# Joining the loop passes of the attentions and standing their fp32 products in one block every other turn

## The edit

In `attention` the loop over passes is unrolled into one pass over all groups; the value products of two key tiles stand together in every second turn; ST and SMAX rings stay as they are, and e_st has one slot more (3 for a0, 4 for a2) or three more (5 for a1). In a1 GpSimd adds the exponentials of two key tiles for five pairs of the 13 key tiles, and the ones product runs on the sum. In layer 3 the copy by ScalarE goes; VectorE reduces each half by itself and then the two results.

```diff
-    E_SLOTS = 3 if beside else 2
+    paired = own_sum and not beside
+    E_SLOTS = 5 if paired else 4 if beside else 3
+    SUM_PAIRS = (KT - 3) // 2 if paired else 0
+    SUM_LAG = 4
-    Q_SLOTS = 4
-    STEPS = 2 * TB
-    more = groups > 2
-    PIECES = {1: {2: 0}, 2: {2: 0, 3: 1}, 3: {1: 0, 2: 1, 3: 2}}[taken]
+    Q_SLOTS = 3 if wide else 4
+    STEPS = groups * TB
+    VALUES_AFTER = 2
-    ahead_of = range(1, STEPS + (1 if more else 0))
+    ahead_of = range(1, STEPS)
...
-        with nc.Fori(0, groups // 2) as i, phase(
+        with phase(
...
+            if paired:
+                @block.gpsimd
+                def _(pool):
+                    for s in range(STEPS):
+                        for m in range(SUM_PAIRS):
+                            n, t = s * SUM_PAIRS + m, s * KT + 2 * m
+                            pool.wait_ge(exp_done, scores_before(s, 2 * m + 1, HG))
+                            if n >= 2:
+                                pool.wait_ge(pair_summed, n - 1)
+                            pool.tensor_tensor(e_pair[:, n % 2, :, :], e_st[:, t % E_SLOTS, :, :],
+                                               e_st[:, (t + 1) % E_SLOTS, :, :], ALU.add).then_inc(pair_added, 1)
...
+                def pair_sum(s, m):
+
+                    n = s * SUM_PAIRS + m
+                    pe.wait_ge(pair_added, n + 1)
+                    for j in range(HG):
+                        last = pe.matmul(C.ps[32 * j:32 * j + 32, SUM, :], C.ones32[:, :], e_pair[:, n % 2, j, :], start=m == 0,
+                                         stop=False)
+                    last.then_inc(pair_summed, 1)
...
                         for j in range(HG):
                             scores(s, kt, j)
                             next_one = maximum_tile(s, next_one, ahead)
-                            if j in PIECES and kt:
-                                values(s, kt - 1, PIECES[j])
-                            elif j in PIECES and s:
-                                values(s - 1, KT - 1, PIECES[j])
+                            if j == VALUES_AFTER and kt % 2 == 0:
+                                key_tiles = [(s, kt - 2), (s, kt - 1)] if kt else [(s - 1, KT - 1)] if s else []
+                                for at, tile_of_keys in key_tiles:
+                                    for n in range(taken):
+                                        values(at, tile_of_keys, n)
+                                if 0 <= kt - SUM_LAG < 2 * SUM_PAIRS:
+                                    pair_sum(s, (kt - SUM_LAG) // 2)
...
-                    dve.wait_ge(s_psum, 2 * (u + 1))
-                    dve.wait_ge(copied, apart_before(u) + 1)
-                    dve.tensor_tensor(m_pairs[0:kw], half_unit(u, 1), first_half[0:kw], ALU.max).then_inc(pairs_max, 1)
+                    for half in range(2):
+                        dve.wait_ge(s_psum, 2 * u + half + 1)
+                        dve.tensor_reduce(m_half[0:kw, half, :], half_unit(u, half).rearrange("p h q -> p q h"), AX.X,
+                                          ALU.max).then_inc(half_max, 1)
+                    halves[0] += 2
+                    dve.wait_ge(half_max, halves[0])
                     if u >= 2:
                         dve.wait_ge(less_max, 2 * (u - 1))
-                    dve.wait_ge(pairs_max, apart_before(u) + 1)
-                    dve.tensor_reduce(m, m_pairs[0:kw].rearrange("p h q -> p q h"), AX.X, ALU.max).then_inc(max_done, 1)
+                    dve.tensor_reduce(m, m_half[0:kw].rearrange("p a q -> p q a"), AX.X, ALU.max).then_inc(max_done, 1)
```

More of the change, by code:

```diff
@@ L896, in attention @@
     SPREAD_AFTER = {0: {}, 1: {0: 1}, 2: {0: 7, 1: 9}}[spreads]
-    TILES_A_TURN = HG + len({3, *PIECES})
+    TILES_A_TURN = HG + 2
     STORES = {16: HG, 32: 1, 64: 2}[dh]
-    ahead_of = range(1, STEPS + (1 if more else 0))
+    ahead_of = range(1, STEPS)
     def tiles_in(s):
@@ L941, in attention @@
         acc = sb("acc", [P, HG, TW]) if beside else None
+        e_pair = sb("e_pair", [P, 2, HG, TW]) if paired else None
         mx_part = sb("mx_part", [P, UNITS, KC])
@@ L1116, in _, with group_loaded @@
                 cut_maxima(dve, 0, 0, smax_done, m_step, mT_ready, mrow_ready, m_out, later_done)
-        with nc.Fori(0, groups // 2) as i, phase(
-                nc, "kv1_in", "kv0_in", "q_in0", "q_in1", "q_in2", "q_in3", "m_out", "m_in", "smax_ready", "smax_done",
+        with phase(
+                nc, "kv0_in", "kv1_in", "q_in0", "q_in1", "q_in2", "q_in3", "m_out", "m_in", "smax_ready", "smax_done",
                 "m_step", "mT_ready", "mrow_ready", "st_ready", "exp_done", "pv_done", "o_ready", "spread", "norm_step",
-                "later_done", "out_done", "acc_pool", "acc_dve", "sum_done") as (
-                block, kv1_in, kv0_in, q_in0, q_in1, q_in2, q_in3, m_out, m_in, smax_ready, smax_done,
+                "later_done", "out_done", "acc_pool", "acc_dve", "sum_done", "pair_added", "pair_summed") as (
+                block, kv0_in, kv1_in, q_in0, q_in1, q_in2, q_in3, m_out, m_in, smax_ready, smax_done,
                 m_step, mT_ready, mrow_ready, st_ready, exp_done, pv_done, o_ready, spread, norm_step,
-                later_done, out_done, acc_pool, acc_dve, sum_done):
+                later_done, out_done, acc_pool, acc_dve, sum_done, pair_added, pair_summed):
             q_in = (q_in0, q_in1, q_in2, q_in3)
+            kv_in = (kv0_in, kv1_in)
             def group(s):
-                if s < STEPS:
-                    return i * 2 + s // TB
-                return (groups - 2) - i * 2
+                return s // TB
+            def group_loaded(g):
+                return 16 * (n_prod + 1) * (g // 2 if g % 2 == 0 else g // 2 + 1)
             def accumulated(s, kt):
@@ L1155, in _, with pairs_added @@
                             accumulate(pool, s, kt, slice(0, POOL_HEADS), acc_pool)
+            if paired:
[9 more added lines that the diff above has]
+                                               e_st[:, (t + 1) % E_SLOTS, :, :], ALU.add).then_inc(pair_added, 1)
+            def pairs_added(t):
+                s, kt = divmod(t, KT)
+                return s * SUM_PAIRS + min(kt // 2 + 1, SUM_PAIRS)
             def loaded_q(s):
@@ L1172, in store @@
                         for j in range(HG):
-                            at = (s // TB) * HG * dh + j * dh
-                            sp.dma_start(out[at:at + dh, bass.ds(i, 1), t].rearrange("p a t -> p (a t)"),
-                                         on[32 * j:32 * j + dh, 0, :]).then_inc(out_done, 16)
+                            at = (g % 2) * HG * dh + j * dh
+                            sp.dma_start(out[at:at + dh, g // 2, t], on[32 * j:32 * j + dh, 0, :]).then_inc(out_done, 16)
                     elif dh == 32:
-                        sp.dma_start(out[:, bass.ds(g, 1), t].rearrange("p a t -> p (a t)"), on[:, 0, :]).then_inc(out_done, 16)
+                        sp.dma_start(out[:, g, t], on[:, 0, :]).then_inc(out_done, 16)
                     else:
@@ L1184, in _ @@
                 for s in range(STEPS):
-                    if s + 2 < STEPS + (2 if more else 0):
-                        if s >= 3:
-                            sp.wait_ge(st_ready, (s - 2) * KT * HG)
+                    if s + 2 < STEPS:
+                        if s + 2 >= Q_SLOTS:
+                            sp.wait_ge(st_ready, (s + 3 - Q_SLOTS) * KT * HG)
                         load_q(sp, s + 2, group(s + 2), q_in[(s + 2) % Q_SLOTS])
[L1189 to L1194, removed]
+                    ahead = group(s) + 1
+                    if s and s % TB == 0 and ahead < groups:
+                        sp.wait_ge(st_ready, s * KT * HG)
+                        load_k(sp, ahead % 2, ahead, kv_in[ahead % 2])
+                        sp.wait_ge(pv_done, s * KT)
+                        load_v(sp, ahead % 2, ahead, kv_in[ahead % 2])
                     if s + 1 in ahead_of:
@@ L1200, in _ @@
                 sp.wait_ge(out_done, 16 * STORES * STEPS)
[L1201 to L1205, removed]
             @block.tensor
@@ L1218, in scores @@
                         r = rows[ch] + (3 if ch == m_chunk else 0)
-                        last = pe.matmul(to, k_st[0:r, s // TB, ch, j, ks], q_st[0:r, s % Q_SLOTS, ch, j, :], start=ch == 0,
+                        last = pe.matmul(to, k_st[0:r, s // TB % 2, ch, j, ks], q_st[0:r, s % Q_SLOTS, ch, j, :], start=ch == 0,
                                          stop=ch == m_chunk)
@@ L1232, in values @@
                     e = e_st[0:kw, (s * KT + kt) % E_SLOTS]
-                    v = v_st[0:kw, s // TB, kt]
+                    v = v_st[0:kw, s // TB % 2, kt]
                     flags = {"start": kt == 0, "stop": kt == KT - 1}
@@ L1239, in values @@
                     if n == pv_banks:
+                        if kt < 2 * SUM_PAIRS:
+                            return
                         for j in range(HG):
```

(39 more changed lines are left out.)

## What the kernel has to compute

```python
def _L0_xattn_ref(q, k, v, v_mask, ...):      # 16 heads of 16, causal and padding masks
    probs = softmax(q_h @ k_h.T / sqrt(16) - masks, axis=-1); out = probs @ v_h
def _L1_xattn_ref(tgt, memory, ...):          # its cross-attention: 8 heads of 32
    a = softmax(qh @ kh.T / sqrt(32), axis=-1); ca = a @ vh
def _L2_xattn_ref(queries, keys, values, ...):# 16 heads of 64
    a = softmax(Q @ K.T, axis=-1); O = a @ V
def _L3_xattn_ref(q, k, v, ...):              # 16 heads of 16, softmax over the heads
    attn = softmax(qh @ kh.T / sqrt(16), axis=1); heads = attn @ vh
```

## Where the time went without the edit

| what | value |
|---|---|
| median of 3 runs | 5399.21 us (5395.94 to 5402.92) |
| profiled execution: its own time / its span | 5393.45 us / 5391.7 us |
| busy in the span: PE, DVE, ACT, POOL | 4371.7, 3653.6, 2269.0, 1736.9 us |
| a0, first pass (8 steps), 144 to 512 us | PE 336.03, DVE 299.25, ACT 273.18, POOL 0.00; clock 0.97 |
| a0, between passes, 512 to 532 us | PE 6.62, DVE 4.57, ACT 4.87; clock 0.59 |
| a0, second pass, 532 to 888 us | PE 328.15, DVE 291.76, ACT 269.06; clock 0.98 |
| a1, one pass (8 steps), 1391 to 1795 us | PE 403.52, DVE 272.74, ACT 267.60, POOL 0.00; clock 0.99 |
| a2, first pass, 2468 to 2990 us | PE 519.25, DVE 397.36, ACT 275.09, POOL 329.58; clock 0.99 |
| a2, second pass, 3030 to 3546 us | PE 513.24, DVE 390.54, ACT 270.15, POOL 331.94; clock 1.00 |
| layer 3, 4091 to 5303 us | PE 834.34, DVE 1174.36, ACT 480.92, POOL 997.90; clock 0.83 |

### One profiled run, no edit

One profiled execution on the slowest core, in us unless ns is written; L12 is line 12 of the kernel. 1 busy time (PEld: TensorE's weight loads), 2 busy tenths in 40 slices (PEclk: granted clock), 3 DMA queues, 4 the chain that ended last, 5 costly groups with the idle time before them and its releaser, 6 DMA issues. The chain is left out here.

```text
span 5391.7 us, 70743 instructions
## 1 busy us (share of the span) xinstructions
PE 4371.7 (81%) x26366; PEld 1851.5 (34%) x26378; DVE 3653.6 (68%) x5134; ACT 2269.0 (42%) x3417; POOL 1736.9 (32%) x1087
## 2 busy tenths in 40 slices
PE   6897996637899888798999899977996667666675
PEld 2332332313222336432222222234443444444443
DVE  7786887564777221247777677742227999999995
ACT  1776774302466412343555455521113344334442
POOL 0000000010000000004666566620005888888882
PEclk8998998869899999898999999988997888888887
DMA  3111010002100002233020202035001000000000
GB/s 128 28 29 30 13 29 25 0 0 60 41 16 8 22 5 100 90 144 80 21 51 21 52 21 51 21 131 88 14 2 35 6 9 9 8 9 6 9 6 19
DMA packets 200114, 193.55 MB, mean 36 GB/s; under 512 B 67785, under 2 KB 171681, under 8 KB 199156
## 3 DMA queue, kind: packets, MB, share of 16 engines
q1 hardware_dynamic: 195636, 180.92, 12.8%
q10 hardware_dynamic: 4160, 8.39, 0.4%
HBM read 122.71 MB, written 59.89 MB: 34 GB/s over the span
## 5 line engine op out<-in xcount | busy, mean ns | idle before, releaser
L1352 ACT ACTIVATE a2e_st<-ps,fp_cols 128x512 f32<-128x512 f32 (+1 forms) x832 | 533.8, 685 | 468.2 <-PE ps L1219 467.8
L1148 POOL TENSOR_TENSOR a2acc<-a2acc,a2e_st 128x1536 f32<-128x1536 f32 (+1 forms) x176 | 619.8, 3521 | 264.6 <-ACT a2e_st L1352 262.6
L1013 DVE TENSOR_REDUCE a2mx_part<-ps 128x1 f32<-128x512 f32 x1088 | 587.2, 569 | 173.3 <-PE ps L995 172.1
L2446 ACT ACTIVATE e_heads<-ps 128x1024 f32<-128x1024 f32 (+1 forms) x416 | 403.0, 1020 | 668.3 <-PE ps L2395 668.3
L2497 POOL TENSOR_TENSOR sum_a<-e_heads 128x1024 f32<-128x1024 f32 (+1 forms) x208 | 489.9, 2355 | 540.2 <-ACT e_heads L2446 539.8
L2501 POOL TENSOR_TENSOR sum_a<-sum_a 128x512 f32<-128x512 f32 (+5 forms) x624 | 508.8, 815 | 48.9
L1219 PE MATMUL ps<-a2q_st,a2k_st 128*128 128x512 f16 (+3 forms) x1664 | 484.1, 383 | 14.6 <-issue 9.5
L1013 DVE TENSOR_REDUCE a0mx_part<-ps 128x1 f32<-128x512 f32 (+1 forms) x816 | 424.5, 565 | 99.4 <-PE ps L995 95.8
L2480 DVE TENSOR_TENSOR e_heads<-e_heads,ps 128x2048 f32<-128x2048 f32 (+1 forms) x208 | 475.7, 2287 | 7.1
L2384 PE MATMUL ps<-q_heads,k_heads 96*128 96x128 bf16 (+1 forms) x3328 | 312.2, 252 | 192.5 <-ACT e_heads L2446 177.7
L1244 PE MATMUL ps<-a2e_st,a2v_st 128*64 128x512 f32 (+1 forms) x1664 | 450.2, 620 | 0.0
(11 more groups left out here) (379 smaller groups left out, 6710.0 us busy)
## 6 DMA issues: line engine op xcount, KB each, us to landing
w<-in_L_ffn_w SPq DMA_DIRECT2D x16, 1024.0 KB, 7.4
a2q_st<-scr_q SPq DMA_DIRECT2D x51, 256.0 KB, 4.6
a2k_st<-scr_k SPq DMA_DIRECT2D x12, 800.5 KB, 11.1
a2v_st<-scr_v SPq DMA_DIRECT2D x5, 1664.0 KB, 16.2
scr_k<-k_part SPq DMA_DIRECT2D x32, 256.0 KB, 2.4
scr_q<-q_part SPq DMA_DIRECT2D x32, 256.0 KB, 2.4
scr_o<-a2on SPq DMA_DIRECT2D x32, 256.0 KB, 2.2
attended<-scr_o ACTq DMA_DIRECT2D x4, 2048.0 KB, 23.3
```

The costliest lines, as they stand in the source:

```text
L1013: last = dve.tensor_reduce(to, src, AX.X, ALU.max)
L1148: eng.tensor_tensor(a, first, e_st[0:kw, t % E_SLOTS, heads_, :], ALU.add).then_inc(mine, 1)
L1352: last = act.activation(to, src, ACT.Exp, scale=exp_scale[0:kw, :])
L2446: act.activation(e_st[0:kw, u % E_SLOTS, HP * half:HP * half + HP, :], half_unit(u, half), ACT.Exp).then_inc(exp_done, 1)
```

## A guess before measuring

The prediction took TensorE as full in a1 and a2 and 91% busy in a0, and VectorE as full in layer 3. Savings of 73 + 70 + 10 - 15 + 40 + 20 + 19 = 217 us gave 5182 us, range 5125 to 5250.

## Timing with the edit

New time over old: 1.0186, so slower.

The kernel became slower: 5497.29 us (median of 4 runs, 5494.51 to 5501.28) against 5397.57 us before on the same chip, a ratio of 1.0186 with a 95% interval of 1.017 to 1.0203. The profiled execution took 5501.28 us with a span of 5499.6 us.

What follows compares the result with a forecast made beforehand.

Steps and rivals of the forecast that it cites:

- a joined block saves TensorE 0.24 us: fp32 products: a lone block costs 1.10 us, one inside a run 0.86, so each block that joins saves about 0.24 us.
- 73 us off a2, 36 off a1 and 10 off a0: Joined fp32 blocks: 19 x 0.24 x 16 steps in a2, 19 x 0.24 x 8 in a1, 23 counted as 10 in a0.
- Bursts cost some of the rest as well; I take off 15 in a1 and a2: a1 and a2: a deduction of 15 us from the summed gain for the cost of bursts.
- the saving of 23: a0: 6 x 0.24 x 16 = 23 us, counted as 10 because ScalarE and VectorE are close behind and the score ring is short.
- sums of pairs: a1: five ones products a step fewer, 5 x 0.86 x 8 = 34 us saved.
- Joined passes and unused maxima: a0 and a2: joining passes saves about 20 us each; dropping the last step's unused maxima (64 products) 10 us each.
- Layer 3: Split unit on VectorE: 3118 ns becomes 2840 with three reductions; 0.28 x 69 = 19 us, all on the path.
- The slower case: Long fp32 blocks starve ScalarE and VectorE; TensorE then waits over 2 us in each of 280 blocks: about 5430 us; slower 0.03.

## Afterwards

### Why the prediction was wrong

The main cause of the slowdown: the fp32 products of two key tiles in one block every other turn. With only that undone, the value pieces back between the scores and everything else of the change kept, the kernel took 5288.0 us in place of 5497.3, against 5397.8 before and a forecast of 5182. The blocks cost 209 us; the rest of the change gained 110.

- **That a joined block saves TensorE 0.24 us was right as a cost and wrong as a gain.** The block is as short as forecast (3.65 us for four pieces in place of 4 x 1.10). With one block in every turn TensorE's busy time in a2 fell from 1040 to 1003 us. The forecast then took 73 us off a2, 36 off a1 and 10 off a0 as time saved. Instead the blocks made the stages 140, 27 and 38 us longer than the same kernel without them.
- **The step that failed is "Bursts cost some of the rest as well; I take off 15 in a1 and a2"** (and 13 us in a0, where the saving of 23 was counted as 10). No working stands behind the 15; the forecast compared ScalarE's and VectorE's sums of busy time with the new length of a1, and they fitted. But these engines are fed through a few PSUM banks, three for scores and three for maxima in a2. In the timeline of a2 with the blocks ScalarE was idle for 3.69 us at a block of 3.65, and VectorE for 1.6. Their work then has to fit between the blocks, TensorE waits there for VectorE to free a bank, and its idle time in a2 is 127 us against 3 with the pieces put back. With the block halved (one key tile in every turn) TensorE is idle for 29 us, and the stage took 1032 us in place of 1183. What three banks can hold for ScalarE, 3 x 0.69 = 2.1 us, was not there when the block began: ScalarE ran dry 0.58 us into it, because TensorE had stood waiting for VectorE just before.
- **A link was missing altogether: what the bursts do to GpSimd and VectorE.** In a2 both add exponentials. After a block GpSimd adds two tiles without a break, and VectorE's additions beside it took 1477 ns on average in place of 899, while TensorE waited for banks of maxima. (With one block in every turn they took 1362 ns and the stage was short, so the stretching costs only together with the long block.) With GpSimd's additions cut to 64 of 512 columns VectorE's, untouched, took 675 ns and the stage 1080 us, 103 us less. Cutting VectorE's own additions took 70 us off, cutting its maxima to a quarter only 57 us, although it took 195 us off VectorE's busy time. So VectorE's total work does not decide it alone; that it is the moment at which VectorE is away from the banks is read from the timelines and not shown by a run of its own.
- **The clock took part.** In a2 it fell from 0.99 to 0.95. With GpSimd's additions cut it was 1.00 and the same products kept TensorE busy for 999 us in place of 1056. That the waits pull the clock down is likely but not shown: in that run TensorE was still idle for 81 us.
- **In a0 no GpSimd is involved, and the blocks cost 38 us there, although they are short.** They take 1.92 us, less than the 2.1 us of three banks. The timeline of the changed kernel, in a stretch at full clock, and the busy times of that stretch and of one with the pieces put back (second row of the second view) show why:

```profile
501.22 1.92 PE L1268 MATMUL ps<-a0e_st,a0v_st 128*32 128x512 f32 x16
...
503.32 0.23 DVE L1016 TENSOR_REDUCE a0mx_part<-ps 128x1 f32<-128x65 f32 x1 [0.54 <-PE ps L998]
...
503.54 4.88 ACT L1387 ACTIVATE a0e_st<-ps,pad_col 128x512 f32<-128x512 f32 x8 [1.87 <-PE ps L1237]
503.75 0.70 DVE L1019 CUSTOM_DVE_ANT_0 ps<-ps,above 128x512 f32<-128x512 f32 x1 [0.21 <-PE ps L998]
...
507.97 1.92 PE L1268 MATMUL ps<-a0e_st,a0v_st 128*32 128x512 f32 x16
```

```profile
497.00:510.50 13.50, 13.08 (x73) 3.95 (x72) 12.00 (x30) 9.71 (x17) 0.00 (x0) 1.00 0.00 0
295.73:307.75 12.02, 12.02 (x73) 3.94 (x72) 12.02 (x32) 9.64 (x17) 0.00 (x0) 1.00 0.01 1
```

  With the pieces put back VectorE has no idle time there and sets the pace: four turns take 12.02 us. With the blocks (another stretch, with as much work for VectorE) it does 12.00 us of work in 13.50, because it runs out of maxima at every block and is idle for 0.54 + 0.21 us. So a block shorter than what the banks could hold costs time too, when the engine that sets the pace runs dry at it. How much of the 38 us this makes over the whole of a0, and how much the clock (0.96 against 0.98), was not measured. The 27 us of a1, of which 22 are idle time of TensorE, were not taken apart either.
- **The other terms were close, but for the sums of pairs.** Joined passes and unused maxima: forecast 30 us in each of a2 and a0, measured 35 and 29 with the pieces put back (the deeper slots of exponentials included). Layer 3: forecast 2840 ns for a split unit, measured 2850; forecast 19 us, measured 24. The sums of pairs in a1 were forecast at 34 us and gave 15 with the pieces put back: TensorE's busy time fell from 404 to 373 us, but it then stood idle for 17 us.
- **The slower case was seen and priced too low in chance.** The forecast named blocks that starve ScalarE and VectorE, after which TensorE waits, at more than 2 us in each of 280 blocks and 5430 us, and gave all slower ends together 3 chances in 100. That was the mechanism. Its price does not add up: 280 blocks at 2 us are 560 us, which on top of 5182 makes 5742 and not 5430. The measured 5497 is 315 us above the forecast, or 1.1 us a block. That 5430 lies near 5497 is luck.

### What to carry to other kernels

Before the products of an engine are gathered into a longer block, ask which neighbour sets the pace between the blocks, and how much work stands ready for it in the buffers when the block begins. If that lasts less long than the block, the neighbour runs dry at every block and what the block saves on its own engine is lost in waits. Banks times the neighbour's time for one is only the most that can stand ready: here a block of 3.65 us against 2.1 cost 140 us in a2, one of 1.94 us gained 11 us there, and one of 1.92 us cost 38 us in a0, where VectorE set the pace. And when several changes come together, read each by its own stage: this one held 110 us of gain that one bad part hid.

### What the runs showed of the hardware that was not expected

- **GpSimd stretches VectorE's additions from SBUF, but not its reductions from PSUM.** Lengths (minimum, median, maximum in ns) of both engines' additions in the changed kernel:

```profile
L1154 POOL TENSOR_TENSOR a2acc<-a2acc,a2e_st x176: 3423/3687/3951, 2507.8 to 3675.1; 128x1536 f32<-128x1536 f32 x160, 65x1536 f32<-65x1536 f32 x16
L1154 DVE TENSOR_TENSOR a2acc<-a2acc,a2e_st x176: 626/802/3751, 2509.8 to 3674.9; 128x512 f32<-128x512 f32 x160, 65x512 f32<-65x512 f32 x16
```

And with GpSimd's additions shortened:

```profile
L1155 POOL TENSOR_TENSOR a2acc<-a2acc,a2e_st x176: 586/591/1103, 2502.3 to 3565.0; 128x192 f32<-128x192 f32 x160, 65x192 f32<-65x192 f32 x16
L1155 DVE TENSOR_TENSOR a2acc<-a2acc,a2e_st x176: 626/682/786, 2504.3 to 3564.9; 128x512 f32<-128x512 f32 x160, 65x512 f32<-65x512 f32 x16
```

The longest VectorE addition, 3751 ns, is about as long as one of GpSimd's, and it falls to 786 ns when GpSimd's are short. An addition of 64 columns beside whole ones of GpSimd took 159 ns at the least, 3487 ns at the most and 1033 ns on average. Both look like waiting for a whole instruction of the other engine rather than running slower. VectorE's reductions from PSUM took 566 ns on average in the changed kernel and 569 before. The Trainium skill, page "SBUF — State Buffer", section "SBUF: two separate sides", says that VectorE and GpSimd share one pair of SBUF ports by an exclusive lock, which a VectorE operation with two SBUF inputs contends for, and that the loser blocks for the whole instruction. The traces agree: 3751 ns at most beside long additions, 786 beside short ones, and no stretching of the reductions, which have their input in PSUM.

- **Stops of TensorE can come with a lower clock, and so cost twice.** Idle time in a2 and the granted clock: idle 127 us at 0.95, 99 us at 0.98, 112 us at 0.97, 3 us at 1.00. With GpSimd's additions short, however, 81 us of idle time went with a clock of 1.00, so the sum of the idle time alone does not decide it, and that the stops are the cause is not shown. The Trainium skill, page "TensorE: Matmul & The Clock Gate", section "A second HAM failure mode: psum-queue depth-cycling", tells of a loop whose small stops while it cycles through PSUM banks make the clock fall and rise again. The traces agree in part: of 148 stretches of 8 us in a2 of the changed kernel 42 have a granted clock under 0.95, and before it was 7 of 135; two consumers with three banks each stand beside TensorE in both. With GpSimd's additions short it was 1 of 135, although TensorE still stopped in between.
